# A sum moved by one instruction on VectorE, and a bias that becomes a row of a weight matrix

## The edit

Three edits.

**The sum's place.** `softplus_sum` of the next chunk stood ahead of unit 7, so behind unit 6's L944. It now stands inside unit 6, behind its two scans and ahead of L944.

**The step bias.** Column 16 of the step part of x_proj's output was zero. The copy of that output into `dbc` (L507) now adds a per-partition column that is 1 in row 16 of each of the two copies of the step rows, and 0 elsewhere, and `w_dt` has the bias in that row; so the step projection's matmul, which takes 32 rows as before, adds the bias itself. To have that row free in the second copy, C's rows move from 80 to 48, and the step rows stay at 64.

**Wide reads.** With no bias left to apply by channel tile, ScalarE reads two tiles at a time: two |s| and two max(s, 0) of 128x512 in place of four and four of 128x256.

```diff
-B_ROW, DT_ROW, C_ROW = 32, 64, 80
+B_ROW, C_ROW, DT_ROW = 32, 48, 64
...
-                act.activation(dbc[:], flat[job_xp(0) % 2][0:DBC, 0:TC], ACT.Copy).then_inc(s["proj_read"], 1)
+                act.activation(dbc[:], flat[job_xp(0) % 2][0:DBC, 0:TC], ACT.Identity,
+                               bias=prm[c // NC][0:DBC, P_ONE:P_ONE + 1]).then_inc(s["proj_read"], 1)
...
-                    for e in range(2):
-                        et = 2 * i + e
-                        bias = prm[c // NC][:, P_DTB + et:P_DTB + et + 1]
-                        act.activation(t1[:, et, :], pp[j % 2][:, e, :], ACT.Abs, bias=bias)
-                        last = act.activation(dl[q][:, et, :], pp[j % 2][:, e, :], ACT.Relu, bias=bias)
-                    last.then_inc(s["proj_read"], 1)
+                    act.activation(t1[:, 2 * i:2 * i + 2, :], pp[j % 2][:], ACT.Abs)
+                    act.activation(dl[q][:, 2 * i:2 * i + 2, :], pp[j % 2][:], ACT.Relu).then_inc(s["proj_read"], 1)
...
                 h_end = da[et][:, b, :, BT - 1]
+                if u == 6 and there("front", c):
+                    softplus_sum(g + 1, c + 1)
                 if b < NB - 1:
                     dve.wait_ge(s["scan_done"], 2 * NU * g + 2 * u + 2)
...
-                     (7, "front", softplus_sum),
...
         w_dt[:, r:r + R, :] = a["L0_attn_dt_w"].transpose(0, 2, 1)
+        w_dt[:, r + R, :] = a["L0_attn_dt_b"]
+    one = np.zeros((NL, P, 1), np.float32)
+    one[:, [R, DT_ROW + R], :] = 1.0
```

More of the change, by code:

```diff
@@ L60 @@
 P_CB = P_CW + ET * TAPS
-P_DTB = P_CB + ET
-P_DP = P_DTB + ET
+P_ONE = P_CB + ET
+P_DP = P_ONE + 1
 P_ALL = P_DP + ET
@@ L1627 @@
         w_dt[:, r:r + R, :] = a["L0_attn_dt_w"].transpose(0, 2, 1)
+        w_dt[:, r + R, :] = a["L0_attn_dt_b"]
+    one = np.zeros((NL, P, 1), np.float32)
+    one[:, [R, DT_ROW + R], :] = 1.0
     per_channel = [a["L0_attn_norm_w"].reshape(NL, DK, P).transpose(0, 2, 1),
                    a["L0_attn_conv_w"].reshape(NL, ET, P, TAPS).transpose(0, 2, 1, 3).reshape(NL, P, -1)]
-    per_channel += [a[k].reshape(NL, ET, P).transpose(0, 2, 1)
-                    for k in ("L0_attn_conv_b", "L0_attn_dt_b", "L0_attn_Dp")]
+    per_channel += [a["L0_attn_conv_b"].reshape(NL, ET, P).transpose(0, 2, 1), one,
+                    a["L0_attn_Dp"].reshape(NL, ET, P).transpose(0, 2, 1)]
     steps = np.arange(BT)
```

## The program it belongs to

```
xb, z  = split(rmsnorm(x) @ in_w)              # 512 channels each
xb     = silu(causal_conv4(xb) + conv_b)
dlt, B, C = split(xb @ xp_w)                   # 16, 16, 16 columns
delta  = softplus(dlt @ dtw + dtb)             # 512 channels
dA     = exp(delta * -exp(a_log))              # 512 channels x 16 states
mi     = delta * B * xb
v = 0.6 * v + mi;  h = dA * h + v              # over the 4096 tokens
y = (sum over states of h * C + dp * xb) * silu(z)
x = x + y @ out_w
```

## Baseline

| what | before |
|---|---|
| median of 3 runs | 2626.07 us (2625.93 to 2626.48) |
| the profiled execution, whole | 2621.17 us |
| its span, first to last instruction | 2619.4 us |
| TensorE busy (matmul) | 2279.0 us, 87% |
| VectorE busy | 1983.3 us, 76% |
| GpSimd busy | 1921.0 us, 73% |
| ScalarE busy | 1710.7 us, 65% |
| granted TensorE clock, mean | 0.94 |

### One profiled run, no edit

How to read it: one execution, slowest core, us unless ns; L and a number is a source line. 1 busy time by engine, 2 the same in 40 slices (tenths; PEclk the granted TensorE clock), 3 DMA queues, 4 the chain that set the end, 5 groups by cost and what they waited for, 6 DMA issues and landing times. The chain is left out here.

```text
span 2619.4 us, 30797 instructions
## 1 busy us (share of the span) xinstructions
PE 2279.0 (87%) x8040; PEld 1339.7 (51%) x8040; DVE 1983.3 (76%) x3026; ACT 1710.7 (65%) x3950; POOL 1921.0 (73%) x1045
## 2 busy tenths in 40 slices
PE   5999999999999998999999999999999866349993
PEld 4545555555555554555555555555555435236662
DVE  1888888888888888888888888888888874652222
ACT  5777777777777778777777777777777643112223
POOL 1788888888888887888888888888888880017773
PEclk8999999999999999999999999999999986569997
DMA  5588888888888888888888888888888896305556
GB/s 174 107 154 157 156 158 156 158 155 158 156 156 157 156 158 165 160 158 166 157 158 157 156 158 157 157 158 157 157 157 157 153 151 210 112 20 103 103 101 157
DMA packets 294721, 390.23 MB, mean 149 GB/s; under 512 B 16864, under 2 KB 206560, under 8 KB 294560
## 3 DMA queue, kind: packets, MB, share of 16 engines
q0 software_dynamic: 215760, 257.98, 64.0%
q1 hardware_dynamic: 77280, 130.65, 15.3%
q10 hardware_dynamic: 1584, 0.54, 0.1%
HBM read 124.36 MB, written 34.08 MB: 60 GB/s over the span
## 5 line engine op out<-in xcount | busy, mean ns | idle before, releaser
L1041 POOL TENSOR_TENSOR da<-da,cb 128x1024 f32<-128x1024 f32 x512 | 1383.0, 2701 | 299.2 <-DVE first L944 171.2
L939 DVE TENSOR_TENSOR_SCAN da<-da,pv 128x512 f32<-128x512 f32 x1024 | 1193.9, 1207 | 17.6
L769 PE MATMUL pv<-mv,ut 128*128 128x512 f32 x2048 | 1021.0, 620 | 118.2 <-DVE da L939 118.2
L556 ACT ACTIVATE da<-dl,rate 128x256 f32<-128x256 f32 x2048 | 845.8, 495 | 34.5 <-PE pY L780 30.1
L769 PEld LDWEIGHTS pv<-mv,ut 128*128 128x128 f32 x2048 | 372.9, 193 | 521.1 <-DVE da L939 275.6
L933 DVE TENSOR_TENSOR pv<-pv,first 128x16 f32<-128x16 f32 x512 | 90.2, 176 | 235.6 <-PE pv L769 227.3
L663 PE MATMUL pp<-xnT,w_in 128*128 128x256 f32 x1024 | 252.6, 392 | 2.8 <-ACT xnT L449 2.8
L663 PEld LDWEIGHTS pp<-xnT,w_in 128*128 128x128 f32 x1024 | 204.9, 200 | 94.3 <-issue 68.0
L689 PE MATMUL pp<-tmp,wdiag 128*128 128x256 f32 x1024 | 239.5, 381 | 0.0
L1072 POOL DMA_DIRECT2D da<-da x128 | 214.2, 1673 | 25.3 <-DMA da<-da 23.6
L689 PEld LDWEIGHTS pp<-tmp,wdiag 128*128 128x128 f32 x1024 | 191.4, 189 | 76.9 <-issue 54.4
(11 more groups left out here) (153 smaller groups left out, 2557.4 us busy)
## 6 DMA issues: line engine op xcount, KB each, us to landing
da<-da POOLq DMA_DIRECT2D x128, 1024.0 KB, 8.3
cb<-c_rows SPq DMA_DIRECT2D x128, 512.0 KB, 5.9
da<-da POOLq DMA_DIRECT2D x128, 512.0 KB, 5.6
da<-da POOLq DMA_DIRECT2D x128, 256.0 KB, 6.9
xo<-seq SPq DMA_DIRECT2D x32, 256.0 KB, 4.7
seq<-xo SPq DMA_DIRECT2D x32, 256.0 KB, 2.2
w<-in_w SPq DMA_DIRECT2D x16, 512.0 KB, 5.4
x_in<-seq SPq DMA_DIRECT2D x31, 256.0 KB, 2.7
```

Source lines behind the costliest of these rows:

```text
L556: ins_ = act.activation(da[et][:, :, n, :], dl[q][:, et, :].rearrange("p (b t) -> p b t", b=NB), ACT.Exp, scale=rate[c // NC][:, et, n:n + 1])
L769: mm = pe.matmul(pv[u % 2][:, h * HN:(h + 1) * HN, :], ut[q][b][:, et * P:(et + 1) * P], mv[q][b][:, h * HN:(h + 1) * HN, :], start=True, ...
L939: dve.tensor_tensor_scan(a[:, to], a[:, to], v[:, to], 0.0, ALU.mult, ALU.add).then_inc(s["scan_done"], 1)
L1041: pool.tensor_tensor(h, h, cb[:, b, :], ALU.mult).then_inc(s["p_done"], 1)
```

## Timing with the edit

Run time went down by 1.8%.

| | before | after |
|---|---|---|
| median of 4 runs each | 2626.28 us | 2580.7 us |
| lowest to highest | 2625.93 to 2628.45 | 2575.18 to 2584.03 |
| the profiled execution, whole | 2621.17 us | 2575.18 us |
| its span | 2619.4 us | 2573.4 us |

The ratio is 0.9823, with a 95% interval from 0.9803 to 0.9842. The change made the kernel 45.6 us faster in the medians, and 46.0 in the profiled executions; the forecast was 44.3. The four runs of the changed kernel lie 9 us apart, the four before 2.5; but of the kernel before 13 further runs stood beside the first experiments, from 2622.82 to 2631.98, and these lie 9 us apart too. So the spread is not the change's.

A forecast was written before the change was run, and what follows sets the result against it. The prediction held that no engine is the bound all the time and each chunk's chain closes through ScalarE's stretch to L563. 26.2 plus 18.1 us gave 44.3, so 2576.9 profiled and 2581.8 median; range 2566 to 2608.

The forecast's parts named there:

- The sum is held up by GpSimd, and free in its new place: VectorE's sum L870 waits out GpSimd's unit 6 multiply, 2.94 us; ahead of L944 it meets nothing and costs 1.13.
- VectorE's 1.82 us there are not the gain; ScalarE's 0.60 are: At unit 7's add VectorE gains 1.82 us; only ScalarE's 0.60 us idle at logarithm L532 counts, 18.1 over the run.
- How the chain closes: Each chunk: TensorE up to the convolution, ScalarE to L563, VectorE's L921 and unit 8, TensorE again; ScalarE's microsecond saves one.
- The wide reads give 0.90, the copy takes 0.08: On ScalarE, four wide reads take 2.11 us for eight's 3.01; L507's bias column adds 0.08; net 0.82 a chunk.
- The sum of the terms: Over 32 chunks, 26.2 us from ScalarE's reads and copy plus 18.1 of logarithm waits: 44.3 us.
- the sum is still held up: Rival: GpSimd's unit 5 multiply delays the moved sum, leaving 26.2 us gain, 2600; chance 0.14 for only one part paying.
- The term of 18.1: ScalarE's 29 waits at the logarithm for the sum L870, 18.1 us over the run, all expected to go.
- that of 26.2: ScalarE's net gain from wide reads less the copy's bias, 32 chunks x 0.82 us = 26.2 us.
- The range: Whole kernel: 8 in 10 between 2566 and 2608 us; the likeliest case's own range 2568 (wide reads at 1.5) to 2592.
- GpSimd's later release costs nothing: L944 comes 1.13 us later; GpSimd's next multiply is untouched and the quarters' DMA keeps some 3.7 us of cover.
- What is late next: ScalarE's exponentials of tile 2 still: VectorE waits 1.3 us at L921, TensorE about 2.5 ahead of unit 10.
- The clock: Rival: TensorE's two waits merge and its low clock lasts two spells' length more; 15 us slower, 2641; chance 0.06.

The follow-up runs named there:

- the pair of added instructions: To the changed kernel, each alone: two 128x128 ScalarE copies a chunk ahead of the softplus's exponential, 2586.57 us; a 128x768 VectorE memset ahead of unit 7, 2573.94 us.
- the four kernels with the same chain: The changed kernel (2580.7 us), its rerun (2579.48), and it with the sum right behind unit 6's release (2577.04) or an added VectorE memset (2573.94).
- the two slow ones with the exponentials first: Changed kernel with tile 2's last exponentials ahead of the logarithm: with the correction moved to ahead of unit 9, 2648.03 us; with nothing else, 2628.26 us.

## Review

### Why the prediction was right, and where it was not

It had 2581.8 us, and 2580.7 came, well inside the range. What the moved sum does is as foretold, and the reason of the wide reads' gain in part; the way by which the chain closes, the price of two rivals and one end of the range are not. Step by step:

- *The sum is held up by GpSimd, and free in its new place.* Shown: 3.0 us to 1.2 in the trace after, and by the kernel with the sum right behind the release, in which the same pair exchanged roles.
- *VectorE's 1.82 us there are not the gain; ScalarE's 0.60 are.* Shown by the moved sum alone (20 us, and the rest as a wait of 60.0) and by the pair of added instructions.
- *How the chain closes.* I had it as L921, unit 8's first scan, "TensorE again" up to the convolution, ScalarE. The second link is wrong. From L918 to the convolution's read the chunk takes 34.79 us with a low spell of TensorE in it and without, so the speed of TensorE's matmuls at unit 10 does not set it; VectorE's own run of 27.9 us without a wait, which comes first on that way, does. TensorE's wait of 2.24 us at unit 10, which I took for evidence, is slack. This changed nothing in the sum, since both gains lie in ScalarE's stretch.
- *The wide reads give 0.90, the copy takes 0.08.* Measured 0.96 and 0.09. The total was right, the reason only in part: I took the price from a read with no column operand and called it width. Three quarters of it were the operand. The Trainium skill's figure of 93 ns for a column operand, "ScalarE: Activation LUTs", section "What ACT_TABLE_LOAD costs", agrees with both measurements: 0.36 to 0.26 us a read, and 379 to 470 ns for the copy.
- *The sum of the terms.* 44.3 for 45.6 measured. But I had written the terms as if each stood for itself, and this step failed where the rivals rest on it. For "the sum is still held up" I had 26.2 us, 2600. The kernel that is just this case, wide reads with the sum at its old place, ran at 2625, 2 us below the kernel before. The term of 18.1 stands by itself (20 measured); that of 26.2 counts only together with it. I had the reason in the rows, namely that the logarithm waited for the sum and not for ScalarE itself, and didn't apply it to the rival.
- *The range.* Its lower end was worked out wrongly. With the wide reads at 1.5 us the terms give 32 x 1.42 + 18.1 = 63.5 us and 2563, not 2568, and that lies below the 2566 of the range.
- *GpSimd's later release costs nothing.* Nothing of it shows: GpSimd waits longer at unit 6 and shorter at unit 7, its wait on L951 down from 123.6 us (the waits of before, on L952) to 43.8. At unit 6 it is 1.87 us longer in the chunk shown and not 1.1, as unit 5's multiply is also through earlier. The eighths' DMAs wait 26.6 us in all for the quarters to land, 23.6 before.
- *What is late next.* L918 1.32 us behind, as worked out (1.3), and TensorE 2.47 ahead of unit 10 (2.5).
- *The clock.* In the chunk shown the low spell is still there behind TensorE's wait, as long as before: by single microseconds the granted clock is 0.69, 0.50, 0.50, 0.61 from 1345 on before, and 0.52, 0.50, 0.50, 0.78 from 1316 on after. The rival that it doubles did not come. Its price was wrong too: it charged each spell's slower matmuls to the chunk, and a chunk with a spell is no longer than one without.

What stays open is which of the four kernels with the same chain, their medians between 2574 and 2581, is the fastest: the executions of each spread over 5 to 10 us, so they can't be told apart. Nor was it tried what the kernel gains when VectorE's run behind L918 is shortened, which by the rows above is on the chain too.

### What to carry to other kernels

Look for one instruction whose median is well over its least, and ask whose instruction it waits out: here an elementwise instruction with two SBUF inputs took 3.0 us or 1.2 according to whether GpSimd's had begun. On the engine that releases GpSimd, put such instructions either in front of the release or directly behind it, with no instruction and no wait between; in front is the safer place: behind the release, waits of 0.53 and 0.27 us were enough to lose in two of 32 chunks. When an engine waits for another's result, work taken out of the waiting engine is worth nothing until what it waits for comes sooner; so price edits together along the chain, and once more for each alone. And test a link of the chain by chunks that differ in it: the busiest engine, TensorE, was slower in some chunks, and these were no longer.

### What the runs showed of the hardware

- VectorE's and GpSimd's instructions with two SBUF inputs each shut the other out whole: the second ended 1.09 us (VectorE, 1.2 long alone) or about 2.2 us (GpSimd, 2.37 alone) after the first. The Trainium skill, "SBUF — State Buffer", section "Who interferes with whom", has this rule; the three kernels in which the order was turned (the sum right behind the release, and the two slow ones with the exponentials first) agree with it.
- A start 0.17 us earlier was enough for VectorE to win, and one 0.30 us later to lose.
- A column operand costs ScalarE 0.09 to 0.10 us an instruction; doubling the width from 256 to 512 columns took the distance of two reads of PSUM only from 0.26 to 0.48 us.
